# An LSTM over skip lengths 1 to 4: 16-bit pairs for recurrent states and weights, and another order of the chunks

## The diff under test

Tokens and weights of length 1 stay in float32r pairs. The weights of lengths 2 to 4 are scaled in the first stage, by a factor made from their norm, and split into two float16 parts. All hidden states are made times 2^15 and split into two float16 parts, which the later lengths read; ScalarE takes the scale back in the gates, and the stage behind the LSTM takes it back when it reads the turned states. The turning sums both parts by two matmuls with a float16 identity. GpSimd's sums of the two parts of states go away. The order of the chunks is a fixed list, in which chunks of length 1 stand between steps of the others; they keep their cell in the buffer of the input gate.

```diff
 def lane_steps():
 
-    steps = []
+    chunk = {}
     for p, chunks in ((1, 8), (2, 4), (3, 3), (4, 2)):
         windows, w0 = T // p, 0
         for c in range(chunks):
             nw = -(-(windows - w0) // (chunks - c))
-            steps += [(p, w0, nw, t) for t in range(p)]
+            chunk[p, c] = (p, w0, nw)
             w0 += nw
-    return steps
+    order = ((1, 0, 0), (1, 1, 0), (2, 0, 0), (1, 2, 0), (2, 0, 1), (1, 3, 0), (2, 1, 0), (2, 1, 1),
+             (3, 0, 0), (3, 0, 1), (1, 4, 0), (3, 0, 2), (1, 5, 0), (2, 2, 0), (2, 2, 1),
+             (3, 1, 0), (3, 1, 1), (1, 6, 0), (3, 1, 2), (4, 0, 0), (4, 0, 1), (1, 7, 0), (4, 0, 2), (4, 0, 3),
+             (2, 3, 0), (2, 3, 1), (3, 2, 0), (3, 2, 1), (3, 2, 2), (4, 1, 0), (4, 1, 1), (4, 1, 2), (4, 1, 3))
+    return [chunk[p, c] + (t,) for p, c, t in order]
 
 
 STEPS = lane_steps()
+
+
+def before(n):
+
+    p, w0, nw, t = STEPS[n]
+    return STEPS.index((p, w0, nw, t - 1))
...
-        Hsum = room[:].rearrange("p (l t b) -> p l t b", l=LANES, t=T)
+        H16hi, H16lo = (room[:, n * TILES * D // 2:(n + 1) * TILES * D // 2].bitcast(F16)
+                        .rearrange("p (l t b) -> p l t b", l=LANES, t=T) for n in range(2))
...
-        WX = sb("WX", [P, 2, MAX_SKIP, 4 * D], F32R, lstm_ctx)
-        WH = sb("WH", [P, 2, MAX_SKIP, 4 * D], F32R, lstm_ctx)
+        WX1 = sb("WX1", [P, 2, 4 * D], F32R, lstm_ctx)
+
+        W16 = sb("W16", [P, 2, 2, MAX_SKIP - 1, 4 * D], F16, lstm_ctx)
+        w_scale2 = sb("w_scale2", [P, 1], F32, lstm_ctx)
+        gate_unscale = sb("gate_unscale", [P, 1], F32, lstm_ctx)
...
+                    def split_w1():
+                        pool.wait_ge(w1_hi, 1)
+                        nc.gpsimd.tensor_tensor(WX1[:, 1, :], W_raw[:, 0, 0:4 * D], WX1[:, 0, :].bitcast(F32),
+                                                ALU.subtract).then_inc(w1_lo, 1)
+
+                    def scale_of_w():
+
+                        pool.wait_ge(w_summed, 1)
+                        nc.gpsimd.tensor_scalar(w_floor[:], w_total[:], LEAST_SQUARES, None,
+                                                ALU.add).then_inc(w_scale_made, 1)
+                        pool.wait_ge(w_scale_made, 1)
+                        nc.gpsimd.tensor_tensor(w_inverse[:], w_floor[:], minus_half[:, 0:1],
+                                                ALU.pow).then_inc(w_scale_made, 1)
+                        pool.wait_ge(w_scale_made, 2)
+                        nc.gpsimd.tensor_scalar(w_scale[:], w_inverse[:], F16_TOP, None,
+                                                ALU.mult).then_inc(w_scale_made, 1)
+                        nc.gpsimd.tensor_scalar(w_scale2[:], w_inverse[:], F16_TOP * H_SCALE, None,
+                                                ALU.mult).then_inc(w_scale_made, 1)
+                        pool.wait_ge(w_scale_made, 4)
+
+                    def scale_w(n):
+                        nc.gpsimd.tensor_scalar(w_raw_part(n), w_raw_part(n), w_scale[:], None,
+                                                ALU.mult).then_inc(w_scaled, 1)
+
                     def split_w(n):
-                        pool.wait_ge(w_hi, n + 1)
-                        hi, lo = (w_part(k, n) for k in range(2))
-                        nc.gpsimd.tensor_tensor(lo, w_raw_part(n), hi.bitcast(F32), ALU.subtract).then_inc(split, 1)
+                        pool.wait_ge(w16_hi, n + 1)
+                        nc.gpsimd.tensor_tensor(w16_part(n, 1), w_raw_part(n), w16_part(n, 0),
+                                                ALU.subtract).then_inc(w16_lo, 1)
...
+                    def square_w(n):
+                        act.wait_ge(w_squared, n)
+                        nc.scalar.activation(w_junk[:], w_raw_part(n), ACT.Square,
+                                             accum_out=w_squares[:, n:n + 1]).then_inc(w_squared, 1)
+
                     def split_w(n):
-                        if n == 0:
-                            act.wait_ge(weights_loaded, 48)
-                        nc.scalar.activation(w_part(0, n), w_raw_part(n), ACT.Copy).then_inc(w_hi, 1)
+                        act.wait_ge(w_scaled, n + 1)
+                        nc.scalar.activation(w16_part(n, 0), w_raw_part(n), ACT.Copy).then_inc(w16_hi, 1)
...
-            hhi = sb("hhi_l", [P, LANES, 512], F32R, ctx)
-            hlo = sb("hlo_l", [P, LANES, 512], F32R, ctx)
+            hhi = sb("hhi_l", [P, LANES, 512], F16, ctx)
+            hlo = sb("hlo_l", [P, LANES, 512], F16, ctx)
...
+            def cell_of(n):
+
+                return "gi" if STEPS[n][0] == 1 else "cell"
...
-                            pe.wait_ge(h_lo[L].sem, h_lo[L].done(0, splits(last_writer(n))))
-                        xs = [state(H, L, n) for H in (Hhi, Hlo)]
+                            pe.wait_ge(h_lo[L].sem, h_lo[L].done(0, last_writer(n)))
+                        xs = [state(H, L, n) for H in ((Hhi, Hlo) if p == 1 else (H16hi, H16lo))]
                         hs = [H[:, L, 0:N] for H in (hhi, hlo)]
                         order = (I, G, F, O) if t else (I, G, O)
+                        WX = WX1[:, :, :] if p == 1 else W16[:, 0, :, p - 2, :]
+                        WH = None if t == 0 else W16[:, 1, :, p - 2, :]
+
                         def mm(W, g, w, v, start=False, stop=False):
-                            return nc.tensor.matmul(ps[:, 4 * L + g, 0:N], W[:, w, p - 1, g * P:(g + 1) * P], v,
+                            return nc.tensor.matmul(ps[:, 4 * L + g, 0:N], W[:, w, g * P:(g + 1) * P], v,
                                                     start=start, stop=stop)
                         for g in order:
...
-                        pe.wait_ge(h_hi[L].sem, h_hi[L].done(0, splits(n)))
+                        pe.wait_ge(h_hi[L].sem, h_hi[L].done(0, before(n) + 1))
                         for g in (I, G):
                             mm(WH, g, 0, hs[0])
                             mm(WH, g, 1, hs[0])
-                        pe.wait_ge(h_lo[L].sem, h_lo[L].done(0, splits(n)))
+                        pe.wait_ge(h_lo[L].sem, h_lo[L].done(0, before(n) + 1))
                         for g in (I, G):
                             mm(WH, g, 0, hs[1], stop=True).then_inc(gate_mm[L][g].sem, 1)
...
-                            nc.vector.tensor_tensor(v["cell"], v["gi"], v["gg"], ALU.mult).then_inc(cell_made[L].sem, 1)
+                            nc.vector.tensor_tensor(v[cell_of(n)], v["gi"], v["gg"], ALU.mult).then_inc(cell_made[L].sem, 1)
...
-                        if final(n):
-                            go, tc = (v[k].rearrange("p (w b) -> p w b", b=LANE_B) for k in ("go", "tc"))
-                            nc.vector.tensor_tensor(state(Hsum, L, n), go, tc, ALU.mult).then_inc(h_made[L].sem, 1)
-                            return
-                        nc.vector.tensor_tensor(v["h32"], v["go"], v["tc"], ALU.mult).then_inc(h_made[L].sem, 1)
+                        nc.vector.scalar_tensor_tensor(v["h32"], v["go"], H_SCALE, v["tc"], ALU.mult,
+                                                       ALU.mult).then_inc(h_made[L].sem, 1)
                         dve.wait_ge(h_made[L].sem, h_made[L].done(0, n + 1))
                         if t < p - 1:
                             h, hi, lo = v["h32"], hhi[:, L, 0:N], hlo[:, L, 0:N]
                         else:
 
                             h = v["h32"].rearrange("p (w b) -> p w b", b=LANE_B)
-                            hi, lo = (state(H, L, n) for H in (Hhi, Hlo))
+                            hi, lo = (state(H, L, n) for H in (H16hi, H16lo))
                         nc.vector.tensor_copy(hi, h).then_inc(h_hi[L].sem, 1)
-                        dve.wait_ge(h_hi[L].sem, h_hi[L].done(0, splits(n + 1)))
-                        nc.vector.tensor_tensor(lo, h, hi.bitcast(F32), ALU.subtract).then_inc(h_lo[L].sem, 1)
+                        dve.wait_ge(h_hi[L].sem, h_hi[L].done(0, n + 1))
+                        nc.vector.tensor_tensor(lo, h, hi, ALU.subtract).then_inc(h_lo[L].sem, 1)
...
-                    def add_halves(L, n):
-                        pool.wait_ge(h_lo[L].sem, h_lo[L].done(0, splits(last_writer(n))))
-                        hi, lo = (state(H, L, n).bitcast(F32) for H in (Hhi, Hlo))
-                        nc.gpsimd.tensor_tensor(state(Hsum, L, n), hi, lo, ALU.add).then_inc(summed[L].sem, 1)
...
+                            for n, H in enumerate((H16hi, H16lo)):
+                                h = H[:, k // 2, k % 2 * P:(k % 2 + 1) * P, unit:unit + 1]
+                                last = nc.tensor.matmul(ps[:, PS_H + unit % BANKS, k * P:(k + 1) * P],
+                                                        h.rearrange("p t o -> p (t o)"), identh[:], start=n == 0,
+                                                        stop=n == 1)
...
```

More of the change, by code:

```diff
@@ L35 @@
 LEAST = 2.0 ** -35
+H_SCALE = 2.0 ** 15
+LEAST_SQUARES = 1e-30
 Y_SLOTS = 6
@@ L71, in recurrent @@
     return sum(step[3] > 0 for step in STEPS[:n])
```

(113 more changed lines are left out.)

## The program it belongs to

```python
# first layer norm and relu, then two graph convolutions give h [32, 256, 128]
for p in range(1, 5):                       # MAX_SKIP = 4
    nw = Tv // p
    wins = h[:, :nw * p, :].reshape(Bv * nw, p, Hd)
    last = _lstm_last(Wih[p - 1], Whh[p - 1], bih[p - 1], bhh[p - 1], wins)
    idx = jnp.arange(nw) * p + (p - 1)
    h = h.at[:, idx, :].set(last.reshape(Bv, nw, Hd))
# one step of _lstm_last
g = x_t @ Wih.T + h @ Whh.T + bias
i, f, gg, o = jnp.split(g, 4, axis=-1)
c = sigmoid(f) * c + sigmoid(i) * tanh(gg)
h = sigmoid(o) * tanh(c)
# then x = x + h, a layer norm, and a second block (graph product, attention, MLP)
```

## The kernel as it stood

| what | value |
|---|---|
| median of 3 runs | 861.6 us |
| the profiled execution, its time | 857.96 us |
| its span in the profile | 856.2 us |
| mean granted TensorE clock | 0.962 of full speed |
| PE, DVE, ACT, POOL busy over the span | 778.5, 667.2, 606.2, 331.9 us |
| matmuls of the LSTM stage (line 798) | 460 + 230 + 256 + 128 = 1074 |
| first LSTM matmul, last one | 126.6 us, 395.5 us |

### Its profile

One profiled execution on the slowest core, in us unless ns is written; L12 is line 12 of the kernel. 1 busy time (PEld: TensorE's weight loads), 2 busy tenths in 40 slices (PEclk: granted clock), 3 DMA queues, 4 the chain that ended last, 5 costly groups with the idle time before them and its releaser, 6 DMA issues.

```text
span 856.2 us, 17520 instructions
## 1 busy us (share of the span) xinstructions
PE 778.5 (91%) x6039; PEld 629.1 (73%) x6039; DVE 667.2 (78%) x1547; ACT 606.2 (71%) x1235; POOL 331.9 (39%) x387
## 2 busy tenths in 40 slices
PE   4999979899999898997479999999999999987993
PEld 4999967677788686776457788787888777775662
DVE  6899867987777867575667888888889888883564
ACT  2677749966665564654457888888888898874765
POOL 5378700000000412000812455555555555554766
PEclk9999999999999999998869999999999999996997
DMA  8000000000000000001000000000000000000112
GB/s 331 3 2 1 1 1 1 0 1 1 0 1 1 0 1 1 0 1 57 0 1 2 2 2 1 0 0 0 0 0 0 0 0 0 1 2 1 38 62 99
DMA packets 5959, 13.15 MB, mean 15 GB/s; under 512 B 913, under 2 KB 2194, under 8 KB 5650
## 3 DMA queue, kind: packets, MB, share of 16 engines
q1 hardware_dynamic: 5906, 12.47, 4.0%
HBM read 8.28 MB, written 4.19 MB: 15 GB/s over the span
## 4 chain that ended last, share of the span: by engine, by line
PE 40%; POOL 4%; ACT 4%; DVE 3%; issue 2%; POOLq 0%; ACTq 0%; DVEq 0%
PE ps L1662 7%; PE ps L1673 7%; PE ps L1686 4%; PE ps L1597 3%; PE ps L1656 3%; PE ps L1610 3%; PE ps L1819 2%; PE ps L1635 2%; PE ps L1604 2%; PE ps L1628 2%; PE ps L1637 2%; PE ps L1640 2%; PE ps L1809 2%; ACT y L1326 1%; POOL rs L1157 1%
## 5 line engine op out<-in xcount | busy, mean ns | idle before, releaser
L798 PE MATMUL ps<-Hhi,WX 128*128 128x512 f32 (+2 forms) x460 | 154.3, 401 | 10.0 <-ACT go_l L842 5.7
L798 PEld LDWEIGHTS ps<-Hhi,WX 128*128 128x128 f32 x460 | 88.3, 192 | 35.0 <-ACT go_l L842 12.1
L842 ACT ACTIVATE l_room<-ps,bias 128x512 f32<-128x512 f32 (+2 forms) x98 | 65.9, 673 | 64.1 <-PE ps L798 62.0
L1239 ACT ACTIVATE prob<-ps,negmax 128x256 f32<-128x256 f32 x256 | 100.6, 485 | 4.6 <-DVE negmax L1390 3.7
L915 POOL TENSOR_TENSOR room<-Hhi,Hlo 128x512 f32<-128x512 f32 x12 | 18.8, 1590 | 203.4 <-DVE Hlo L903 203.4
L798 PE MATMUL ps<-Hlo,WX 128*128 128x512 f32 (+2 forms) x230 | 91.3, 397 | 0.0
L1390 DVE TENSOR_REDUCE negmax<-ps 128x4 f32<-128x1024 f32 x64 | 78.3, 1223 | 12.0 <-PE ps L1662 11.4
L1398 DVE TENSOR_TENSOR probT<-ps,probT 128x512 f16<-128x512 f32 x128 | 82.2, 683 | 5.8 <-ACT probT L1248 5.4
L798 PE MATMUL ps<-hhi_l,WH 128*128 128x512 f32 (+2 forms) x256 | 75.3, 396 | 7.2 <-DVE hhi_l L901 7.2
L1248 ACT ACTIVATE probT<-ps 128x512 f16<-128x512 f32 x128 | 69.3, 595 | 10.7 <-PE ps L1673 10.7
L1673 PE MATMUL ps<-ident,prob 128*128 128x128 f32 x512 | 69.2, 279 | 6.2 <-ACT prob L1239 4.2
(11 more groups left out here) (207 smaller groups left out, 2097.1 us busy)
## 6 DMA issues: line engine op xcount, KB each, us to landing
X<-in_x SPq DMA_DIRECT2D x8, 512.0 KB, 8.1
out<-res SPq DMA_DIRECT2D x16, 256.0 KB, 2.0
room<-in_Wih SPq DMA_DIRECT2D x1, 1024.0 KB, 12.0
room<-in_Whh SPq DMA_DIRECT2D x1, 1024.0 KB, 13.0
l_room<-in_rows SPq DMA_DIRECT2D x1, 576.0 KB, 3.3
adjT<-in_adjT SPq DMA_DIRECT2D x1, 256.0 KB, 2.7
adj_sb<-in_adj SPq DMA_DIRECT2D x1, 256.0 KB, 4.0
l_room<-in_W SPq DMA_DIRECT2D x2, 128.0 KB, 2.8
```

Source lines behind the costliest of these rows:

```text
L798: return nc.tensor.matmul(ps[:, 4 * L + g, 0:N], W[:, w, p - 1, g * P:(g + 1) * P], v, start=start, stop=stop)
L842: a = nc.scalar.activation(buf[dst[g]][:, L, 0:N], ps[:, 4 * L + g, 0:N], ACT.Tanh if g == G else ACT.Sigmoid, bias=bias[:, 4 * (p - 1) + ...
L1239: last = nc.scalar.activation(prob[:, s % 2, h, :], scores(s)[:, h, :], ACT.Exp, bias=negmax[:, s % 2, h:h + 1])
```

## Expected

TensorE was taken to bound the LSTM (126.6 to 396 us), except in length-1 chunks, where VectorE and ScalarE are full. The terms summed as 861.6 - 23 - 15 + 18 + 1 + 1 = 843 us, range 830 to 857.

## On the chip

Change in run time: +1.1%.

The changed kernel took 869.36 us (median of 4 runs, 868.74 to 871.98) where the kernel before took 861.3: a ratio of 1.0106, with a 95% interval of 1.0074 to 1.0138. It is slower by 8 us between the medians, or 9 by the ratio. The profiled span went from 856.2 to 867.6 us, and the mean granted TensorE clock from 0.962 to 0.947.

A forecast was written before the change was run, and what follows sets the result against it.

The forecast's parts named there:

- The 16-bit matmuls gain 23 us: LSTM: 930 of 1074 matmuls become 16-bit and lose the price of wide weights, 224 instead of about 247 us.
- Spreading the chunks of length 1 gives back 15 us: LSTM: spread length-1 chunks fill the 15 us they lose, 49.4 us for 34.6 of matmuls, as recurrent steps leave VectorE idle.
- The new waits cost 18 us: LSTM: first steps right behind their writers wait, about 4 us at three places, 1 to 2 at five, about 18 in all.
- The graph stage costs 1 us more: Graph stage: scaling and squaring of weights on ScalarE and GpSimd costs 0 to 2 us, entered as 1.
- the last splits 1 us: End of the LSTM: splits of the last states add 4 to 5 us of VectorE work, 1 us of it exposed.
- the second transposes nothing: Turning of the states: the second transposes cost nothing, as they replace slower float32 ones.
- The prediction's strongest way to end slower: LSTM: 16-bit passes keep the 0.24 us pace, leaving new waits beside a small spreading gain, 868 us; chance of slower 0.04.

## Afterwards

### Why the prediction was wrong

The forecast was 843 us, faster by 18; measured were 869.36, slower by 8 to 9. The main cause is the new order of the chunks. At eight places the first step of a chunk stands right behind the step that writes the states it reads, and TensorE waits for gates, cell, tanh, state and its two parts; behind most of these waits its clock is low for a few us. Together this cost 11.2 us of idle time and 9.8 us of slower matmuls in the LSTM. With the old order put back and everything else changed, the kernel took 849.9 us, 19.5 less. With the new order alone, on the float32r kernel, 882.5 us, 22.5 above the kernel before. An order that is still spread but keeps such steps apart took 847.31 us.

Point by point:

- **The 16-bit matmuls gain 23 us, not half of TensorE's time.** Right in kind, somewhat too large. As many matmuls as before move the same columns. One of 512 columns went from 0.24 us (products with the token) or 0.232 (with the hidden state) to 0.216, one of 448 from 0.206 to 0.189: about 18 us for the 930 matmuls, as an estimate from the starts in both traces. With the old order put back, TensorE's busy time for the LSTM's 1074 matmuls fell by 24.0 us, from 255.81 to 231.84, but about 4 of these are less time at the lower clock, so that the 24.0 come so near to 23 is in part luck.
- **Spreading the chunks of length 1 gives back 15 us.** This step failed, and it was a misreading of the profile. The LSTM's first 49.4 us, which were set against "34.6 us of matmuls" for length 1, held 60 + 116 = 176 matmuls by the profile's own counts, and length 1 has only 144. The others belong to the first chunk of length 2. 176 x 0.24 are 42.2 us, so only 7 us were lost there; the 144 themselves were through after 39.3 us (at 165.9), 4.7 more than 34.6. About 2 of these are the lower clock in the stage's first 5 us (its first 12 matmuls took 4.9 us, at 0.50), and every other order measured starts at the lower clock too, for 3 to 6 us. That VectorE and ScalarE were nearly full there did not mean that TensorE lost much. Measured, the order that spreads the chunks but keeps dependent steps apart shortened the LSTM against the old order by 1.6 us.
- **The new waits cost 18 us.** The place was right and the size too small. The prediction put 4 us behind each of three writers of length 1 (measured 4.3, 4.8 and 5.1) and 1 to 2 us behind each of five recurrent writers (measured 2.4 to 3.2 each). The waits for the low part of a state (nine, as both lanes waited at one of the eight places) came to 29.0 us. Part of it replaced shorter waits: all of TensorE's idle time in the LSTM is 11.2 us more than in the old order with the same arithmetic (33.1 against 21.9).
- **No term for the clock behind a wait.** This was left out of the sum, and it is what made the order so dear. Behind the two longest waits TensorE ran at 1.2 GHz for about 4 us, behind four more (3.1 to 4.3 us) for most of that time, and the same matmuls took 241.66 us where they take 231.84 in the old order: 9.8 us. When the waits were filled with matmuls that nobody reads, the work behind them started no sooner, the LSTM's mean clock went from 0.94 to 0.99, and the kernel took 861.21 us, 8.2 less. The kernel before showed the cost already: behind waits of 2.6 and 2.3 us, which ended at 294.0 and 324.0, its clock stood at 0.50 for over 3 us each.
- **No term for what shorter matmuls leave uncovered.** Even in the old order TensorE's idle time in the LSTM rose from 13.4 to 21.9 us, 8.5 more. TensorE's waits there are for ScalarE's last gate (13.3 us in 15 waits) and the high part of the hidden state (8.5 us in 9). The chain from gates to hidden state did not get shorter with the matmuls. It got longer: ScalarE's gates with the scale as an operand take 777 ns instead of 688 (median), and ScalarE's busy time in the LSTM rose by 16 us. This is read from the traces; how much of the 8.5 us is due to the longer gates no run told. The Trainium skill, page "ScalarE: Activation LUTs", section "What ACT_TABLE_LOAD costs", has about 93 ns for each operand of one value per partition; the trace agrees with 89.
- **The graph stage costs 1 us more, the last splits 1 us, the second transposes nothing.** The first is too small. The LSTM's first matmul starts 3.1 us later in the changed kernel, and 3.4 to 5.2 us later than before in the three further kernels with the same first stage. Its last matmul and the next stage's first graph product are 1.6 us further apart, all of it ahead of the first transpose: from there to the graph product it is 8.04 us in both kernels.

So the LSTM's account is -24.0 (busy time in the old order, most of it pace) + 8.5 (chain uncovered) + 11.2 (waits of the new order) + 9.8 (lower clock) = +5.5 us, and with 6 us outside of it the span grew by 11.4. The prediction's strongest way to end slower gave 868 us (its own terms add up to 866.6), almost the measured time, but for a reason that did not occur: it had the 16-bit matmuls keep the old pace. They sped up as forecast, and the time was lost elsewhere.

The three microseconds ahead of the LSTM were read from traces only. The timeline of VectorE there shows where some of them may go: an instruction that took 1.03 to 1.22 us all 16 times in the kernel before takes 2.09 and 1.99 us in two of its 16 executions, both beside new work of GpSimd:

```profile
109.48 0.69 DVE L562 SCALAR_TENSOR_TENSOR h_lo<-room,h_hi 128x512 fp32r<-128x512 f32 x1
109.59 1.61 POOL L448 TENSOR_TENSOR W<-room,W 128x512 f16<-128x512 f32 x1
110.09 2.09 DVE L548 SCALAR_TENSOR_TENSOR Hlo<-room,Hhi 128x512 fp32r<-128x512 f32 x1
111.18 2.88 POOL L443 TENSOR_SCALAR room<-room,w_scale 128x512 f32<-128x512 f32 x1
```

The Trainium skill, page "GPSIMD Engine Reference", section "1. Specifications", says that GpSimd shares its memory interfaces with VectorE and contends with VectorE instructions that read two tensors. The instruction of 2.09 us is such a one, and its length agrees. But the one of 0.69 us at 109.48 reads two tensors beside the same GpSimd instruction and took no longer than before, and no run took the GpSimd work away, so this cause is not shown.

### What to carry to other kernels

When steps are reordered to fill gaps, list for every step which step wrote its inputs, and keep one step of other work between them; in this kernel an adjacent pair cost 2.4 to 5.1 us of waiting, and behind a wait of 4.8 us another 2.3 us at the lower clock. Before a stretch of the profile is called lost, count the instructions in it against those that should be there. A change that shortens the bounding engine's instructions gains less than their sum once the chain through the other engines is no longer covered, so price that chain too.

### What the runs showed of the hardware that was not expected

- A wait of 4.8 us of TensorE was followed by 4 us at half the granted clock (0.50). With matmuls of no use in that wait and seven others the clock behind it stayed at 1.00, and the kernel became 8.2 us faster with 83 matmuls more. The length of a wait did not decide it alone: in the changed kernel the clock stayed at 1.00 behind one of 2.4 us, in the kernel before it fell to 0.50 behind one of 2.3.
- A float16 matmul of 512 columns was issued every 0.216 us, a float32r one every 0.23 to 0.24: going from float32r pairs to float16 pairs was worth 7 to 10% of the pace, though weight loads went from 188 to 98 ns.
- A per-partition scale operand made ScalarE's gates 89 ns longer, 16 us of busy time over 182 instructions.
